# Softmax division of the second layer on ScalarE, and the order of weight splits around it

## The chip, the cores and the metric
One Trainium2 chip, 8 of its cores. Each core computes one of the 8 rows of the batch, from the same weights, with no exchange between cores. The metric is the device time of the slowest core in microseconds (us), the median of several executions. Engines of a core: TensorE (PE; its weight loads PEld), VectorE (DVE), ScalarE (ACT), GpSimd (POOL) and SyncE (SP), which here issues all DMAs.

## The reference
Six sublayers on x of 128 x 512 per core, each added to x. The second one, which the change touches most:

```python
# L0_xattn: 32 heads of 128, 8 steps of 4 heads in the kernel
x  = rmsnorm(x, ln_weight)
h_q = (x @ w_q.T);  h_k = (ctx @ w_k.T);  h_v = (ctx @ w_v.T)
score = h_q h_k^T + position_bias            # 128 x 128 per head
score = where(m, score, -inf); score = softmax(score); score = where(m, score, 0)
out = (score @ h_v) @ w_out.T
```

The others: L0_attn (weights from 4-bit codes, causal), L0_ffn (8 experts of rank 64, the top two, so two products: lora_A and lora_B), L1_attn (32 heads of width 16), L1_xattn (32 query heads of 128, 8 key heads, biases) and L1_ffn (512 x 512 and an adapter).

## The kernel before
**Layers.** `SELFATT` is L0_attn, `CROSS0` is L0_xattn (the second layer), `"moe"` is L0_ffn, `NARROW` is L1_attn, `CROSS1` is L1_xattn, `"ffn"` is L1_ffn. An attention layer runs in steps s = 0 to 7 of four heads (and two more steps that drain it).

**Blocks.** All weights come as blocks of 128 x 2048 f32 (1 MB, 1.05 million bytes), named (layer, kind, i) with kind q, k, v or o, in the fixed order `ORDER`. A step of CROSS0 uses q(s), k(s+1), o(s-2), v(s+1). SyncE loads a block in two halves into one of 5 raw slots (`weights_raw`), as soon as the slot's last reader is done. A full-precision product is made of three fast ones, so each block is split: ScalarE copies each half (128x1024) to a rounded high part (`high`, L256, `weights_split`), then VectorE (`low_vector`, L278, up to 128x1024 at once) and GpSimd (`low_gpsimd`, L270, 128x512 at once) subtract it from the raw half for the low part. `pool_tiles` says how many of a block's four tiles GpSimd takes, the rest are VectorE's. `high(task)` and `low(task)` bring their engine's own list up to `split_end(task)`, four to six blocks past the task; `hold` leaves the last ones for later. TensorE uses a block in 12 matmuls: 8 (L157), then 4 that need the low part of the input (L162).

**A step of CROSS0 on TensorE**: turn the keys, project q(s) and k(s+1), 8 matmuls of o(s-2), then in between `turn_probs(s-1)` and `turn_q(s)` (transposes, L629), 4 matmuls of o, `attend(s-1)` (L785, needs `probsT` from ScalarE), `scores(s)` (mask by L753, then L771, needs `qT` from ScalarE and `kT_step` from VectorE), project v(s+1).
**On VectorE**: `keys_of_step` (kT_step copy, L1338), `invert` (L1300 reciprocal of the exponentials' sums, L1303 times `row_any`), the product probs * inv_sum (L1311, `normalize`), splits, `row_max` (L1292, L1295), `out_low` (L1276), `values_of_step` (v_step copy, L1386, needs the v projection), splits.
**On ScalarE**: reads q (L970), copies of halves, reads k (L972), copies, `probs_back` (L977), `queries_back` (L1013), a copy, `out_high` (L995), a copy, `exps` (L986, four heads), copies. SyncE also loads a position bias of 256 KB in each step. In SELFATT ScalarE does the product instead: four 128x128 activations with inv_sum as scale (L1019).
Each engine works through its own list in order; all waits are on semaphores, so an instruction that waits holds back everything behind it on its engine.

Between layers `norm` adds `y_bank` to x, TensorE turns the centered x and ScalarE copies it back (`xT`, L961) ahead of the next product.

Of the kernel before, what the change touches and what calls it, by code (L numbers as in the profile page):

```python
# [28 lines left out]
STEPS = NH // G  # L29
# [14 lines left out]
SELFATT, CROSS0, NARROW, CROSS1 = 0, 1, 2, 3  # L44
# [64 lines left out]
def pool_tiles(n):  # L109

    layer, kind, i = ORDER[n]
    if n in CODE_NUMBER:
        return 0
    if layer == CROSS0:
        return int((kind == "o" and i < STEPS - 2) or (kind == "v" and i != 1) or (kind, i) in (("k", 0), ("k", 1)))
    return 2

# [73 lines left out]
class WeightStream:  # L191
# [67 lines left out]
    def low_gpsimd(self, pool, end, hold=0):  # L259

        for unit in self._take("pool", POOL_LOW_BEFORE[end] - hold):
# [3 lines left out]
            for task, semaphore, count in ((("moe", "a", 0), self.probs_ready, 2 * STEPS + 1),  # L265
                                           (("moe", "b", 0), self.hidden_ready, 1)):
                if n == NUMBER[task] and t == 0:
                    pool.wait_ge(semaphore, count)
# [34 lines left out]
def decoder(nc, a, out):  # L303
    with ExitStack() as ctx:
# [104 lines left out]
        def parts(layer, s):  # L409

            return HALVES if (layer, s) in TAILS else ((1, range(G)),)

        def query_parts(layer, s):
# [530 lines left out]
        def _(act):  # L944
# [88 lines left out]
            def attention(layer):  # L1033
                for s in range(STEPS + 2):
                    if 1 <= s <= STEPS and layer == SELFATT:
                        normalize(layer, s - 1)
# [91 lines left out]
            high((CROSS1, "k", 1))  # L1128
            high(("moe", "b", 0))

# [19 lines left out]
        def _(dve):  # L1150
# [154 lines left out]
            def normalize(layer, s):  # L1305
                for part, heads in parts(layer, s):
                    invert(layer, s, part, heads)
                    dve.wait_ge(inverted, inversions(layer, s, part))
                    p = heads4(probs_slot(layer, s))[:, heads.start:heads.stop]
# [30 lines left out]
            def cross_attention_step(layer, s):  # L1340
# [8 lines left out]
                if layer == CROSS0:  # L1349
                    if s >= 1:  # L1350
                        low(step_blocks(layer, s - 1)[-1])
                    for task in step_blocks(layer, s):
                        if task[1] in "qk" and task != (CROSS0, "k", 2):
                            low(task)
                if s < STEPS and layer == CROSS1:
                    for part, heads in query_parts(layer, s):
# [5 lines left out]
                                                 ALU.mult, ALU.add).then_inc(q_ready, 1)  # L1362
                    low((layer, "q", s))
                if (CROSS1, "v", 1) in step_blocks(layer, s):
                    values_back(1)
                if s < STEPS and (layer, s) != (CROSS0, 0):
                    row_max(layer, s)
                if (layer, s) == (CROSS0, 1):
                    low((CROSS0, "k", 2))
                if s >= 1:  # L1370
# [363 lines left out]
```

## Time and profile before
| | us |
|---|---|
| median of 3 runs | 411.72 (410.84 to 437.29) |
| the profiled execution | 409.74 |
| its slowest core (6), span | 408.2 |
| the other cores' spans | 398.9 to 406.4 |
| PE busy / DVE / ACT / POOL, of 408.2 | 371.2 / 289.0 / 239.7 / 117.2 |

The span is counted from a core's first instruction to its last; 1.5 us of the execution lie outside it. The 437 us run is a disturbed one. CROSS0 lies at about 136 to 258 us of core 6, moe at 258 to 276, NARROW at 276 to 320, CROSS1 from 320 on. TensorE is busy nearly all the time, so what counts is each of its pauses and who ends it. A timeline row gives start, length, engine, line, operation, out<-in, and in brackets how long the engine sat idle before and who released it.

### The profile page before, as it was taken

The page shows a single profiled execution, that of the slowest core. Times are in us where ns is not written, and L with a number is a line of the kernel's source. Part 1 is how long each engine was busy: PE and PEld are TensorE (multiplying, and loading weights), DVE is VectorE, ACT ScalarE, POOL GpSimd, SP SyncE. Part 2 cuts the span into 40 slices and gives each one's busy share as a digit, 9 for nine tenths or more (in the row PEclk, how much of TensorE's full clock was granted, in tenths as well). Part 3 has the DMA queues.
Part 4 walks back from the last instruction along what each step waited for, and adds up shares of the span by engine and source line. Part 5 has one row for each costly group of instructions (what it writes and reads, how often), then busy time and mean ns, then how long its engine had stood idle before and what let it go on. Part 6 is the DMA issues. An engine that isn't in the chain of part 4 may idle for free.

```text
span 408.2 us, 6368 instructions; the slowest of 8 cores (398.9 to 408.2 us)
## 1 busy us (share of the span) xinstructions
PE 371.2 (91%) x1681; PEld 265.9 (65%) x1681; DVE 289.0 (71%) x441; ACT 239.7 (59%) x541; POOL 117.2 (29%) x94
## 2 busy tenths in 40 slices
PE   1889999999999896899999989886989898999996
PEld 1345555555565576688888878765668567777764
DVE  0577677766466997989978888644795568887743
ACT  4002534434765786778888878562753367888530
POOL 0012111100321110221122042563870286765401
PEclk9989999999999998999999999988998999999999
DMA  6999889999988899999999967687294057980000
GB/s 147 250 307 321 237 213 282 291 226 229 231 256 254 279 316 292 318 298 300 324 291 324 337 169 277 144 209 267 41 310 166 2 157 219 263 272 20 0 2 26
DMA packets 28754, 90.49 MB, mean 222 GB/s; under 512 B 4352, under 2 KB 5120, under 8 KB 28720
## 3 DMA queue, kind: packets, MB, share of 16 engines
q1 hardware_dynamic: 28720, 90.09, 75.2%
q8 instruction: 15, 0.25, 0.3%
q14 instruction: 19, 0.16, 0.2%
HBM read 89.81 MB, written 0.26 MB: 221 GB/s over the span
## 4 chain that ended last, share of the span: by engine, by line
PE 73%; DVE 9%; DMA 7%; issue 5%; ACT 3%; SPq 1%; DVEq 0%; POOL 0%; ACTq 0%; POOLq 0%
PE proj_bank L157 13%; PE y_bank L173 8%; PE y_bank L157 7%; PE proj_bank L173 7%; PE proj_bank L162 7%; DMA weights_raw<-weights_q 5%; PE score_bank L771 5%; PE y_bank L162 4%; DVE weights_split L278 4%; PE turn_bank L629 4%; PE outT_bank L793 3%; PE probsT_bank L629 3%; PE outT_bank L785 2%; DMA weights_raw<-weights_k 2%; ACT weights_split L256 1%
## 5 line engine op out<-in xcount | busy, mean ns | idle before, releaser
L270 POOL TENSOR_TENSOR weights_split<-weights_raw,weights_split 128x512 fp32r<-128x512 f32 x65 | 94.1, 1472 | 133.7 <-DVE masked_scores L1292 72.7
L256 ACT ACTIVATE weights_split<-weights_raw 128x1024 fp32r<-128x1024 f32 x114 | 115.9, 1052 | 23.2 <-PE y_bank L162 8.6
L278 DVE TENSOR_TENSOR weights_split<-weights_raw,weights_split 128x1024 fp32r<-128x1024 f32 (+1 forms) x89 | 116.7, 1350 | 8.2 <-ACT weights_split L256 7.2
L157 PE MATMUL proj_bank<-weights_split,contextT 128*128 128x512 f32 x160 | 42.1, 404 | 2.7 <-DVE v_step L1386 1.5
L173 PE MATMUL y_bank<-weights_raw,v_step 128*128 128x512 f32 x88 | 44.5, 592 | 0.0
L157 PE MATMUL proj_bank<-weights_split,xT 128*128 128x512 f32 x144 | 38.5, 411 | 3.8 <-ACT xT L961 2.5
L157 PE MATMUL y_bank<-weights_split,outT 128*128 128x512 f32 x144 | 38.4, 410 | 1.8 <-POOL weights_split L270 1.3
L157 PEld LDWEIGHTS proj_bank<-weights_split,contextT 128*128 128x128 f32 x160 | 29.1, 188 | 11.1 <-issue 5.1
L986 ACT ACTIVATE probs<-score_bank,neg_max 128x128 f32<-128x128 f32 x74 | 26.1, 367 | 15.1 <-DVE neg_max L1295 15.0
L157 PEld LDWEIGHTS y_bank<-weights_split,outT 128*128 128x128 f32 x144 | 27.6, 194 | 9.4 <-issue 2.9
L157 PEld LDWEIGHTS proj_bank<-weights_split,xT 128*128 128x128 f32 x144 | 26.2, 192 | 9.5 <-issue 4.7
L1544 POOL TENSOR_TENSOR q_tok<-direct,crossed 128x512 f32<-128x512 f32 x9 | 11.5, 1278 | 70.5 <-DVE crossed L1253 66.8
L173 PE MATMUL proj_bank<-weights_raw,v_step 128*128 128x512 f32 x64 | 31.2, 592 | 0.0
L624 PE MATMUL proj_bank<-scales,row_choice 128*128 128x512 f32 x27 | 18.2, 674 | 11.5 <-DVE scales L1411 8.5
L977 ACT ACTIVATE probsT<-probsT_bank 128x512 f32<-128x512 f32 (+1 forms) x24 | 13.8, 575 | 25.1 <-PE probsT_bank L629 25.1
L1295 DVE TENSOR_REDUCE neg_max<-score_bank 128x4 f32<-128x512 f32 (+1 forms) x19 | 12.8, 674 | 21.0 <-PE score_bank L771 19.5
L1173 DVE SCALAR_TENSOR_TENSOR weights_raw<-weights_raw,proj_bank 128x512 f32<-128x512 int32 x27 | 18.4, 682 | 7.6 <-DMA weights_raw<-weights_q 3.8
L629 PEld LDWEIGHTS probsT_bank<-ident,probs 128*128 128x128 f32 x104 | 12.5, 144 | 15.7 <-issue 14.7
L162 PE MATMUL proj_bank<-weights_split,contextT 128*128 128x512 f32 x80 | 22.2, 399 | 0.0
L173 PEld LDWEIGHTS y_bank<-weights_raw,v_step 128*128 128x128 f32 x88 | 15.9, 190 | 9.6 <-issue 8.1
L629 PE MATMUL probsT_bank<-ident,probs 128*128 128x128 f32 x104 | 16.5, 281 | 6.0 <-DVE probs L1311 5.6
L1013 ACT ACTIVATE qT<-turn_bank 128x512 f32<-128x512 f32 x17 | 10.1, 596 | 19.3 <-PE turn_bank L629 19.3
(222 smaller groups left out, 651.3 us busy)
## 6 DMA issues: line engine op xcount, KB each, us to landing
weights_raw<-weights_q SPq DMA_DIRECT2D x50, 512.0 KB, 8.3
weights_raw<-weights_o SPq DMA_DIRECT2D x50, 512.0 KB, 7.2
weights_raw<-weights_k SPq DMA_DIRECT2D x24, 512.0 KB, 8.5
weights_raw<-weights_v SPq DMA_DIRECT2D x24, 512.0 KB, 8.9
head_mask<-in_position_bias SPq DMA_DIRECT2D x8, 256.0 KB, 9.3
head_mask<-in_scales SPq DMA_DIRECT2D x6, 256.0 KB, 8.2
kT_step<-in_scales SPq DMA_DIRECT2D x4, 256.0 KB, 9.6
weights_raw<-weights_moe_a SPq DMA_DIRECT2D x2, 512.0 KB, 6.8
```

Of the source, the lines that this page charges most:

```text
L157: pe.matmul(out, stationary(HI, kt), moving(part, kt), start=first and kt == 0 and part == HI, stop=False, skip_group_check=True)
L162: done = pe.matmul(out, stationary(LO, kt), moving(HI, kt), start=False, stop=last and kt == KT - 1, skip_group_check=True)
L173: done = pe.matmul(out, stationary(kt), moving(kt), start=first and kt == 0, stop=last and kt == KT - 1, skip_group_check=True)
L256: act.activation(self.split_tiles(n, HI, half * h, half * (h + 1)), self.raw_tiles(n, half * h, half * (h + 1)), ACT.Copy).then_inc(self.h ...
L270: pool.tensor_tensor(self.split_tiles(n, LO, t, t + 1), self.raw_tiles(n, t, t + 1), as_f32(self.split_tiles(n, HI, t, t + 1)), ALU.subtra ...
L278: dve.tensor_tensor(self.split_tiles(n, LO, a, z), self.raw_tiles(n, a, z), as_f32(self.split_tiles(n, HI, a, z)), ALU.subtract).then_inc( ...
L624: pe.matmul(bcast_bank(r), row_choice[:, row:row + 1].broadcast_to([128, 128]), scales[:, r // SCALE_ROWS, :], start=True, stop=True).then ...
L629: last = pe.transpose(bank[:, h * 128:(h + 1) * 128], tok[:, h * 128:(h + 1) * 128], ident[:])
L771: last = pe.matmul(bank[:, h * 128:(h + 1) * 128], qT[:, h, :], keys, start=not masks, stop=True, skip_group_check=True)
L977: act.activation(probsT[:, cols_of(heads)], turned_probs(layer, s, part)[0][:, cols_of(heads)], ACT.Copy)\
L986: last = act.activation(probs_slot(layer, s)[:, h * S:(h + 1) * S], src[:, h * S:(h + 1) * S], ACT.Exp, bias=neg_max[:, slot(layer, s), h: ...
L1173: dve.scalar_tensor_tensor(raw, raw.bitcast(I32), 8.0, row, ALU.subtract, ALU.mult)\
```

## The change
Three things. (1) In CROSS0, steps 0 to 6, the product probs * inv_sum goes from VectorE (one 128x512 tensor_tensor) to ScalarE (four 128x128 activations at the top of the next step); VectorE still makes inv_sum. Step 7 stays as it was. (2) GpSimd gets no tile of block ("moe","b",0); VectorE takes its first half too; GpSimd's wait for `hidden_ready` moves to the next block, (NARROW,"q",0). ScalarE's `high(("moe","b",0))` ahead of the norm of NARROW is gone, so its two copies fall to the `high` behind that norm. (3) VectorE's splits stand elsewhere in the first steps: in CROSS0 steps 0 and 1 the `low` calls for q and k are gone (and `hold=1` for k 2), so these splits come later; in CROSS1 steps 0 and 1 `low(q)` stands behind `row_max`.

```diff
-    return 2
+    return 2 * ((layer, kind) != ("moe", "b"))
...
-                                           (("moe", "b", 0), self.hidden_ready, 1)):
+                                           ((NARROW, "q", 0), self.hidden_ready, 1)):
...
+        def normalized_by_scalar(layer, s):
+            return layer == SELFATT or (layer == CROSS0 and s < STEPS - 1)
...
-                    if 1 <= s <= STEPS and layer == SELFATT:
+                    if 1 <= s <= STEPS and normalized_by_scalar(layer, s - 1):
                         normalize(layer, s - 1)
...
             high((CROSS1, "k", 1))
-            high(("moe", "b", 0))
...
                     invert(layer, s, part, heads)
+                    if normalized_by_scalar(layer, s):
+                        continue
...
-                        if task[1] in "qk" and task != (CROSS0, "k", 2):
+                        if task[1] in "qk" and s >= 2:
                             low(task)
...
-                    low((layer, "q", s))
+                    if s >= 2:
+                        low((layer, "q", s))
...
+                if layer == CROSS1 and s < 2:
+                    low((layer, "q", s))
                 if (layer, s) == (CROSS0, 1):
-                    low((CROSS0, "k", 2))
+                    low((CROSS0, "k", 2), hold=1)
```

ScalarE, a step of CROSS0 before, from the exponentials on:

```order
L986 ACTIVATE probs,exp_sum<-masked_scores,neg_max 128x128 x4
L256 ACTIVATE weights_split<-weights_raw 128x1024 x2
L970 ACTIVATE q_tok<-proj_bank,factor 128x512
L256 ACTIVATE weights_split<-weights_raw 128x1024 x2
L972 ACTIVATE k_tok<-proj_bank 128x512
L256 ACTIVATE weights_split<-weights_raw 128x1024 x2
L977 ACTIVATE probsT<-probsT_bank 128x512
L1013 ACTIVATE qT<-turn_bank 128x512
```

The same place now:

```order
L989 ACTIVATE probs,exp_sum<-masked_scores,neg_max 128x128 x4
L256 ACTIVATE weights_split<-weights_raw 128x1024 x2
L1022 ACTIVATE probs<-probs,inv_sum 128x128 x4
L973 ACTIVATE q_tok<-proj_bank,factor 128x512
L256 ACTIVATE weights_split<-weights_raw 128x1024 x2
L975 ACTIVATE k_tok<-proj_bank 128x512
L256 ACTIVATE weights_split<-weights_raw 128x1024 x2
L980 ACTIVATE probsT<-probsT_bank 128x512
L1016 ACTIVATE qT<-turn_bank 128x512
```

The four products stand between the copies and the read of q; all that follows in the step is queued behind them and behind their wait for inv_sum.

VectorE, CROSS0 steps 0 to 1 before (from the first row maximum):

```order
L1295 TENSOR_REDUCE neg_max<-masked_scores 128x4
L278 TENSOR_TENSOR weights_split<-weights_raw,weights_split 128x512
L278 TENSOR_TENSOR weights_split<-weights_raw,weights_split 128x1024 x3
L1338 COPY kT_step<-turn_bank 128x512
L1300 RECIPROCAL inv_sum<-exp_sum 128x4
L1303 TENSOR_SCALAR inv_sum<-inv_sum,row_any 128x4
L1311 TENSOR_TENSOR probs<-probs,inv_sum 128x512
```

and now:

```order
L1297 TENSOR_REDUCE neg_max<-masked_scores 128x4
L278 TENSOR_TENSOR weights_split<-weights_raw,weights_split 128x512
L278 TENSOR_TENSOR weights_split<-weights_raw,weights_split 128x1024
L1342 COPY kT_step<-turn_bank 128x512
L1302 RECIPROCAL inv_sum<-exp_sum 128x4
L1305 TENSOR_SCALAR inv_sum<-inv_sum,row_any 128x4
L278 TENSOR_TENSOR weights_split<-weights_raw,weights_split 128x1024 x4
```

Two splits of 128x1024 moved from ahead of the reciprocal to behind it, and the product left.

ScalarE between moe and NARROW before, from the read-back of the second keys of CROSS1:

```order
L1005 ACTIVATE kT_all<-turn_bank,bias_k 128x128 x4
L256 ACTIVATE weights_split<-weights_raw 128x1024 x4
L961 ACTIVATE xT<-turn_bank 128x256
L961 ACTIVATE xT<-score_bank 128x256
L256 ACTIVATE weights_split<-weights_raw 128x1024 x2
```

and now:

```order
L1008 ACTIVATE kT_all<-turn_bank,bias_k 128x128 x4
L256 ACTIVATE weights_split<-weights_raw 128x1024 x2
L964 ACTIVATE xT<-turn_bank 128x256
L964 ACTIVATE xT<-score_bank 128x256
L256 ACTIVATE weights_split<-weights_raw 128x1024 x4
```

Two of the four copies ahead of `xT` now stand behind it.

## Rows read from the trace of the kernel before
**Rows 1.** The cores: span from first to last instruction, mean granted clock
```profile
core 1: 404.8 us, clock 0.972
core 6: 408.2 us, clock 0.979
```
**Rows 2.** Windows, core 6: length, busy us per engine (instructions), PEclk, DMA share, GB/s
```profile
core 6: us, PE busy (x) PEld busy (x) DVE busy (x) ACT busy (x) POOL busy (x), PEclk, DMA share, GB/s
192.00:208.00 16.00, 16.00 (x86) 13.42 (x85) 13.76 (x19) 12.49 (x23) 3.47 (x3) 1.00 0.99 317
282.00:284.00 2.00, 2.00 (x6) 1.60 (x5) 1.38 (x3) 0.00 (x0) 1.44 (x1) 0.51 0.78 317
```
**Rows 3.** Timeline, core 6, TensorE: two neighbouring steps of CROSS0
```profile
204.96 1.05 PE L771 MATMUL score_bank<-kT_step,qT 128*128 128x128 f32 x8
...
218.34 1.05 PE L785 MATMUL outT_bank<-probsT,v_step 128*128 128x128 f32 x8
...
219.47 1.05 PE L771 MATMUL score_bank<-kT_step,qT 128*128 128x128 f32 x8
```
**Rows 4.** Timeline, core 6, ScalarE, the same step
```profile
212.17 0.69 ACT L970 ACTIVATE q_tok<-proj_bank,factor 128x512 f32<-128x512 f32 x1 [0.85 <-PE proj_bank L162]
...
214.92 0.60 ACT L972 ACTIVATE k_tok<-proj_bank 128x512 f32<-128x512 f32 x1 [0.17 <-PE proj_bank L162]
...
217.31 0.58 ACT L977 ACTIVATE probsT<-probsT_bank 128x512 f32<-128x512 f32 x1
```
**Rows 5.** Timeline, core 6, VectorE, the same step
```profile
208.93 0.69 DVE L1386 COPY v_step<-proj_bank 128x512 f32<-128x512 f32 x1 [0.66 <-PE proj_bank L162]
...
212.48 0.69 DVE L1311 TENSOR_TENSOR probs<-probs,inv_sum 128x512 f32<-128x512 f32 x1
```
**Rows 6.** Timeline, core 6, ScalarE: the four products of a SELFATT step
```profile
42.62 1.28 ACT L1019 ACTIVATE probs<-probs,inv_sum 128x128 f32<-128x128 f32 x4 [0.38 <-DVE inv_sum L1300]
```
**Rows 7.** Timeline, core 6, TensorE: CROSS0 steps 1 and 2
```profile
156.15 1.08 PE L629 MATMUL probsT_bank<-ident,probs 128*128 128x128 f32 x4 [3.94 <-DVE probs L1311]
...
159.79 1.05 PE L771 MATMUL score_bank<-kT_step,qT 128*128 128x128 f32 x8
...
168.32 2.11 PE L157 MATMUL proj_bank<-weights_split,contextT 128*128 128x512 f32 x8 [1.46 <-DVE v_step L1386]
...
175.98 1.05 PE L771 MATMUL score_bank<-kT_step,qT 128*128 128x128 f32 x8
```
**Rows 8.** Timeline, core 6, VectorE: splits of step 0, products of steps 1, 2, 6
```profile
149.42 4.76 DVE L278 TENSOR_TENSOR weights_split<-weights_raw,weights_split 128x512 fp32r<-128x512 f32 x4
...
169.19 0.69 DVE L1311 TENSOR_TENSOR probs<-probs,inv_sum 128x512 f32<-128x512 f32 x1
...
184.87 0.69 DVE L1311 TENSOR_TENSOR probs<-probs,inv_sum 128x512 f32<-128x512 f32 x1
...
243.09 0.69 DVE L1311 TENSOR_TENSOR probs<-probs,inv_sum 128x512 f32<-128x512 f32 x1
```
**Rows 9.** Timeline, core 6, TensorE: CROSS0 step 7
```profile
243.92 0.63 PE L629 MATMUL probsT_bank<-ident,probs 128*128 128x128 f32 x4 [1.06 <-DVE probs L1311]
...
245.75 1.05 PE L785 MATMUL outT_bank<-probsT,v_step 128*128 128x128 f32 x8
```
**Rows 10.** Timeline, core 6, TensorE: moe's second product, NARROW's first
```profile
271.69 3.65 PE L157 MATMUL y_bank<-weights_split,outT 128*128 128x512 f32 x8 [1.30 <-POOL weights_split L270]
...
281.25 3.06 PE L157 MATMUL proj_bank<-weights_split,xT 128*128 128x512 f32 x8 [2.46 <-ACT xT L961]
284.11 1.72 PE L162 MATMUL proj_bank<-weights_split,xT 128*128 128x512 f32 x4
```
**Rows 11.** Timeline, core 6, ScalarE: the last copy ahead of xT
```profile
279.77 1.06 ACT L256 ACTIVATE weights_split<-weights_raw 128x1024 fp32r<-128x1024 f32 x1 [0.20 <-DMA weights_raw<-weights_q]
```
**Rows 12.** Timeline, core 1, TensorE: NARROW's first product there
```profile
278.23 2.09 PE L157 MATMUL proj_bank<-weights_split,xT 128*128 128x512 f32 x8 [0.43 <-ACT xT L961]
```
**Rows 13.** Timeline, core 6, TensorE: CROSS1 step 1
```profile
334.11 0.63 PE L629 MATMUL probsT_bank<-ident,probs 128*128 128x128 f32 x4 [0.61 <-DVE probs L1311]
...
339.00 2.06 PE L157 MATMUL proj_bank<-weights_split,xT 128*128 128x512 f32 x8 [1.03 <-DVE v_all L1402]
```

## The prediction
> **What bounds the kernel now.** I read first the spans of the cores [rows 1], then the windows of the second layer (CROSS0) [rows 2], then TensorE's timeline for its pauses, and last what the engine that ends each pause did before it. In a middle stretch of CROSS0 TensorE is busy 16.00 of 16.00 us, VectorE 13.76, ScalarE 12.49, and the DMA engines 0.99 [rows 2]. A step lasts 14.5 us there (the scores of two neighbouring steps start at 204.96 and 219.47 [rows 3]). So the middle steps are TensorE's, and there is nothing to win in them. Its pauses lie at the edges: 3.94 us for the product of probabilities in step 1 and 1.46 us for v_step in step 2 [rows 7], 1.06 in step 7 [rows 9], 1.30 for GpSimd's split and 2.46 for xT around moe [rows 10], 0.61 and 1.03 in CROSS1 [rows 13]. The change aims at all of these; the question is what it costs in the middle.
>
> **The middle steps: a loop through ScalarE.** I count from the end of a step's scores (206.01 = 204.96 + 1.05 [rows 3]). VectorE's inverse sum is there when its product could start, at 212.48 [rows 5], 6.47 us later: it first copies v_step, which waits for TensorE's v projection (the 0.66 idle at 208.93 [rows 5]), so dropping VectorE's 0.69 us product doesn't make the inverse earlier. ScalarE's products can start only then. Four of them lasted 1.28 us in the first layer [rows 6], and the next instruction starts some 0.1 before the last ends: 1.18. Then the old list: from the read of q at 212.17 to probsT at 217.31 it took 5.14 us, of which 0.17 was waiting [rows 4]: 4.97. probsT takes 0.58 and about 0.1 to reach TensorE: 0.7. From attend at 218.34 to the end of the scores at 220.52 is 2.18 [rows 3]. Sum 6.47 + 1.18 + 4.97 + 0.7 + 2.18 = 15.5 us, against TensorE's own 14.5. Before, the read of q did not wait for the inverse, and ScalarE even idled 0.85 us ahead of it [rows 4]. So ScalarE's order becomes the bound, and each middle step (3 to 4, 4 to 5, 5 to 6) gets 1.0 us longer, with a pause ahead of attend: +3.0. Bounds a step: 0 if ScalarE's idle time hides the products (a rival below), 1.3 if the 0.17 of waiting stays and a hand-over costs 0.1 more; I take 1.0, from the rows as they stand.
> The Trainium skill (VectorE: DVE Perf Modes, the section on the TRN2 errata) says that an SBUF-source instruction of ScalarE costs 224 cycles plus its elements at 1.2 GHz, so that many small tiles pay the fixed part each time; this speaks against four pieces of 128. By it four take an estimated 1.17 us, and the trace's 1.28 for them is close; the loop would be 0.1 shorter.
>
> **The first steps.** Step 0: VectorE's four splits at 149.42 took 4.76 us [rows 8]; two of 128x1024 go, about 1.17 each, so the inverse (155.3 before: the pause's end at 156.15 less the product and 0.1) is ready at 153.0. Products until 154.3, TensorE turns them at 154.4 instead of 156.15 [rows 7]. ScalarE then still reads q and k (1.1 us) before probsT, so attend starts at 156.0 and the scores end at 158.2, against 160.84 before (159.79 + 1.05): 2.6 us early, part of it because a turn of 1.08 us [rows 7] was at a lowered clock (0.63 in step 7 [rows 9]). Step 1 to 2: the product stood 8.35 us behind the scores (169.19 [rows 8] less 160.84); VectorE now has no late split in front of its maximum, I take 0.9 off: 7.45. With 1.18 + 4.9 + 0.7 + 2.2 the loop is 16.4, the old distance was 16.2 (177.03 less 160.84 [rows 7]), v_step's 1.46 wait going for it. Early by 2.4. Step 2 to 3: there VectorE also splits small_w, and its product stood 7.84 us behind (184.87 less 177.03 [rows 7, 8]); loop 7.84 + 1.18 + 4.97 + 0.7 + 2.18 = 16.9, +2.4. So the lead is spent at step 3. Step 7: inverse at 243.09 [rows 8], products to 244.3, read of q 0.6, two copies 1.9, probsT and hand-over 0.7: attend at 247.5 instead of 245.75 [rows 9]: +1.75. What is late next: nothing behind it, since the last steps of CROSS0 go by TensorE again. CROSS0 in all: -2.4 + 2.4 + 3.0 + 1.75 = +4.75, and +0.2 for one more split of about 1.2 us on VectorE in its last step, most of it covered by the 8 matmuls of the last o.
>
> **Around moe.** The second product of moe waited 1.30 us for GpSimd, which begins this block only when the gate is done; now VectorE has split it long before. -1.3. Its 8 matmuls took 3.65 us instead of 2.1 as for 8 at full clock [rows 7, 10]: -1.6 if the clock holds. ScalarE's xT stood behind a copy that waited for its DMA until 279.77 [rows 11]; now xT comes first: the 2.46 us pause goes. Behind it the granted clock was 0.51 [rows 2], which is 1.2 GHz against 2.4, and the 12 matmuls took 3.06 + 1.72 for about 2.1 + 1.05 [rows 10]: -1.6. Sum -7.0; nothing is owed for the two copies behind xT, as ScalarE idles there (0.00 busy from 282 to 284 [rows 2]). If the clock falls all the same, only -3.8.
>
> **CROSS1.** row_max goes ahead of a split of about 1.8 us, and values_back too: the pauses 0.61 and 1.03 [rows 13] go: -1.6. The splits have the 8 matmuls behind them as cover; without it they cost back the same 1.6.
>
> **Sum.** +4.95 - 7.0 - 1.6 = -3.7: core 6 from 408.2 to 404.5. But core 6 has most of the moe pauses: core 1, at 404.8 [rows 1], waited only 0.43 for xT, at full clock [rows 12]. It pays +4.95 and gets back 1.6 + 0.4: 407.7 at most. The slowest core is then between 404.5 and 407.7, I take 406.1. With the 1.54 outside the span: 407.6, against 409.74 for this execution. That execution is 2.0 below the median of the runs and 1.1 below the next; I add 1 and give 408.5, about 0.8% less than 411.72.
>
> **Rivals.**
> *ScalarE hides the products* (faster). It idles 3.5 of 16 us [rows 2], more than 1.18. If the wait for the inverse falls into that idle time, the middle stays at 14.5, step 2 is 4.1 early (2.6 and the 1.46), step 7's pause goes too: -5.0 in CROSS0, -13.6 in all on core 6, less on the others: about 399.5. Against it: the idle lies ahead of the exponentials and of the reads, and the loop above runs through it. The Trainium skill (Perfetto Trace Analysis, Identifying the Most-Contended Engine) would say so as well: the engine with the highest occupancy is the one to work on, and ScalarE is not it. By that rule the time is this rival's.
> *Late weights on ScalarE's loop* (slower than before). The DMA is at 0.99 [rows 2], and a step's four blocks and its position bias, 4.46 million bytes, take 14.1 us at 317 GB/s. In the step of [rows 4] no copy waited, but one did before xT [rows 11]. Now such a wait would add to the loop in full. At 0.65 us in each of five steps (3 to 7) the gain is gone; at 1.2 it is 408.5 + 6 = 414.5. Against it: the step is longer now, so the DMA has more time.
> *The clock falls in the new pauses.* In step 3 TensorE pauses 2.4 us, in step 7 twice about 1.4. After 3.94 the clock was down (1.08 for a turn of 0.6 [rows 7]), after 1.46 not (2.11 for 8 [rows 7]). If it falls both times and around moe, I take 1.5 each for the first two: 411.5.
>
> **Chances.** My forecast 0.62 (own range 405 to 411), hidden products 0.14, late weights 0.12, clock 0.12. The range goes from 400 to 413: it takes in half of the first rival, all of the clock's and the mild end of late weights. A measurement here tells about 2% from no change, 403.5 to 420: faster 0.12 (most of the first rival), same 0.85, slower 0.03.
>
> **What would show it.** Middle steps of CROSS0 at 15.5 us with a pause of 1.0 ahead of attend (L785), released by probsT, and 2.4 in step 3; ScalarE's products waiting for inv_sum. Step 1's turn at 154.4 with a pause near 2.2 instead of 3.94. No wait for GpSimd or for xT around moe, PEclk 1.0 there. No wait for v_all in CROSS1. Middle steps of 14.5 us, or pauses that a DMA ends, would prove me wrong.

## The result, and the profile after

| | before | after |
|---|---|---|
| median of 20 runs each, side by side | 410.17 | 413.54 |
| ratio, after to before (95% interval) | | 1.0063 (1.0032 to 1.0094) |
| forecast | | 408.5 (400 to 413) |

The kernel became 0.6% slower; the forecast was 0.8% faster. In some executions of every version a die or both get a lower clock, as cores 2 and 3 did in the profiled one behind NARROW (granted 0.88 from 320 us on), and in the batches of experiments 5 to 12 the kernel before had a core at 0.913 or less in every run, so there I compare the cores whose mean granted clock is 0.965 or more (below: at full clock).

The cores after (before: [rows 1]):

```profile
core 1: 408.0 us, clock 0.987
core 2: 413.8 us, clock 0.957
...
core 6: 405.3 us, clock 0.986
```

Core 6, the slowest before, gained 2.9 us. But the six cores at full clock have 407.1 on average, all eight before had 403.3. The table shows where it went: from TensorE's timeline of each core I took the start of CROSS0 (its first product with xT), the ends of the scores of its steps, and the starts of the last o, of moe's block b, of NARROW's small product and of its o. Means over the eight cores, in the last row after over the six, us:

| stage | before | after | difference | forecast (core 6) |
|---|---|---|---|---|
| start of CROSS0 to scores of step 1 | 24.4 | 23.2 | -1.2 | -2.6 |
| scores of step 1 to 2 | 15.9 | 17.6 | +1.7 | +0.2 |
| scores of step 2 to 3 | 14.9 | 17.0 | +2.1 | +2.4 |
| steps 4 to 6 | 43.7 | 46.5 | +2.7 | +3.0 |
| step 7 | 12.9 | 14.7 | +1.8 | +1.75 |
| last o to block b | 16.9 | 16.3 | -0.6 | -1.1 |
| block b to NARROW's small product | 11.6 | 8.6 | -3.0 | -5.7 |
| small product to NARROW's o | 31.4 | 32.3 | +0.8 | 0 |
| NARROW's o to the end | 90.9 | 90.6 | -0.4 | -1.6 |

(The difference of a row is rounded by itself. Between step 7 and the last o lie 7.1 in both.) They add up to +4.0; CROSS0 started 0.3 earlier by chance. That is, but for 0.1, the 3.8 between the cores.

**The middle.** TensorE, core 6 [rows 3]:

```profile
202.12 1.13 PE L788 MATMUL outT_bank<-probsT,v_step 128*128 128x128 f32 x8 [0.73 <-ACT probsT L980]
203.32 1.05 PE L774 MATMUL score_bank<-kT_step,qT 128*128 128x128 f32 x8
...
217.58 1.13 PE L788 MATMUL outT_bank<-probsT,v_step 128*128 128x128 f32 x8 [0.71 <-ACT probsT L980]
218.78 1.05 PE L774 MATMUL score_bank<-kT_step,qT 128*128 128x128 f32 x8
```

ScalarE and VectorE there [rows 4, 5]:

```profile
210.83 1.28 ACT L1022 ACTIVATE probs<-probs,inv_sum 128x128 f32<-128x128 f32 x4 [1.15 <-DVE inv_sum L1305]
...
216.86 0.58 ACT L980 ACTIVATE probsT<-probsT_bank 128x512 f32<-128x512 f32 x1
```

```profile
210.51 0.23 DVE L1305 TENSOR_SCALAR inv_sum<-inv_sum,row_any 128x4 f32<-128x4 f32 x1
```

A step lasts 218.78 - 203.32 = 15.46, with 0.7 of pause ahead of attend. The products wait 1.15 for the inverse, take 1.28, and probsT comes 6.03 after they start. The loop closes: from the end of the scores (204.37) to the products 6.46 (forecast 6.47), to probsT 6.03 (6.15), to attend 0.72 (0.7), to the end of the next scores 2.25 (2.18). The windows say the same [rows 2]:

```profile
core 6: us, PE busy (x) PEld busy (x) DVE busy (x) ACT busy (x) POOL busy (x), PEclk, DMA share, GB/s
...
204.00:220.00 16.00, 15.29 (x83) 12.63 (x82) 11.86 (x15) 13.61 (x26) 2.54 (x2) 1.00 0.99 294
```

ScalarE is busy 13.61 of 16.00 us, idle 2.4, and still it ends the pause of every step.

**The first steps**, core 6 [rows 7]:

```profile
150.29 0.63 PE L632 MATMUL probsT_bank<-ident,probs 128*128 128x128 f32 x4 [2.25 <-ACT probs L1022]
...
151.83 2.05 PE L788 MATMUL outT_bank<-probsT,v_step 128*128 128x128 f32 x8 [0.33 <-ACT probsT L980]
...
154.10 1.53 PE L774 MATMUL score_bank<-kT_step,qT 128*128 128x128 f32 x8
...
171.04 1.05 PE L774 MATMUL score_bank<-kT_step,qT 128*128 128x128 f32 x8
```

The pause is 2.25 instead of 3.94, and then attend takes 2.05 and the scores 1.53 where they take 1.13 and 1.05 at full clock. On core 1 the scores of step 1 came early and step 2 lost it all. ScalarE, then TensorE, core 1:

```profile
168.41 1.06 ACT L256 ACTIVATE weights_split<-weights_raw 128x1024 fp32r<-128x1024 f32 x1 [0.56 <-DMA weights_raw<-weights_o]
170.57 1.06 ACT L256 ACTIVATE weights_split<-weights_raw 128x1024 fp32r<-128x1024 f32 x1 [1.10 <-DMA weights_raw<-weights_o]
171.53 0.58 ACT L980 ACTIVATE probsT<-probsT_bank 128x512 f32<-128x512 f32 x1
```

```profile
172.26 1.13 PE L788 MATMUL outT_bank<-probsT,v_step 128*128 128x128 f32 x8 [3.08 <-ACT probsT L980]
```

Two copies wait for their transfers, 1.66 us in all, and probsT is behind them.

**Step 7 and the last o**, core 6: TensorE [rows 9], and VectorE ahead of the last row.

```profile
244.81 0.63 PE L632 MATMUL probsT_bank<-ident,probs 128*128 128x128 f32 x4 [1.64 <-ACT probs L1022]
...
247.76 1.13 PE L788 MATMUL outT_bank<-probsT,v_step 128*128 128x128 f32 x8 [0.81 <-ACT probsT L980]
...
260.12 1.16 PE L162 MATMUL y_bank<-weights_split,outT 128*128 128x512 f32 x4 [0.88 <-DVE outT L1278]
```

```profile
253.94 5.69 DVE L278 TENSOR_TENSOR weights_split<-weights_raw,weights_split 128x1024 fp32r<-128x1024 f32 x3
259.56 0.41 DVE L1278 TENSOR_TENSOR outT<-outT_bank,outT 128x256 fp32r<-128x256 f32 x1
```

ScalarE and GpSimd at that time:

```profile
253.41 2.00 ACT L256 ACTIVATE weights_split<-weights_raw 128x1024 fp32r<-128x1024 f32 x2
...
254.23 8.77 POOL L270 TENSOR_TENSOR weights_split<-weights_raw,weights_split 128x512 fp32r<-128x512 f32 x4 [13.04 <-DVE probs L1315]
```

Three splits took 5.69, where three of 1.22 take 3.6: by themselves 1.22, 2.32 and 2.32. Before, there were two here (1.22 and 1.88). It is not a wait for ScalarE's copies, as I expected ahead of experiment 8: the second of them ended at 255.41, the third split began at 257.32. GpSimd was at its own splits from 254.23 on. In all eight cores of this trace a split of 128x1024 took 1.21 to 1.23 whenever GpSimd had none of its own running (392 of them), and 2.08 in the median, up to 2.32, where GpSimd's covered more than half of it (148). `out_low` stands behind the three, 2.2 later than without this. The 0.88 is on every core.

**moe** [rows 10], core 6: no wait for GpSimd or xT, full clock.

```profile
273.44 2.09 PE L157 MATMUL y_bank<-weights_split,outT 128*128 128x512 f32 x8
...
279.17 2.09 PE L157 MATMUL proj_bank<-weights_split,xT 128*128 128x512 f32 x8
```

**NARROW's end**, the four L643 (now L646) matmuls ahead of o, on core 0 before and on core 6 after:

```profile
308.59 1.17 PE L643 MATMUL proj_bank<-causal,identR 128*128 128x512 f32 x4
```

```profile
312.63 2.05 PE L646 MATMUL proj_bank<-causal,identR 128*128 128x512 f32 x4
314.48 2.50 PE L157 MATMUL y_bank<-weights_split,outT 128*128 128x512 f32 x8
```

Before, one core in eight went through here at full clock (30.2 us from the small product to o, the others 31.3 to 32.6), after none (31.5 to 32.6).

**CROSS1** [rows 13]. TensorE, and VectorE's product that it waits for, with GpSimd beside it:

```profile
340.91 0.63 PE L632 MATMUL probsT_bank<-ident,probs 128*128 128x128 f32 x4 [1.39 <-DVE probs L1315]
```

```profile
339.27 1.50 DVE L1315 TENSOR_TENSOR probs<-probs,inv_sum 128x512 f32<-128x512 f32 x1
```

```profile
335.80 7.34 POOL L270 TENSOR_TENSOR weights_split<-weights_raw,weights_split 128x512 fp32r<-128x512 f32 x4 [2.10 <-ACT weights_split L256]
```

The pauses of 0.61 and 1.03 are gone; one of 1.39 came at the next turn. The product that it waits for was as slow before, but TensorE came later to it:

```profile
341.16 0.18 DVE L1300 RECIPROCAL inv_sum<-exp_sum 128x4 f32<-128x4 f32 x1
341.44 1.49 DVE L1311 TENSOR_TENSOR probs<-probs,inv_sum 128x512 f32<-128x512 f32 x1
```

From the end of the scores to this turn TensorE took 5.7 before (337.97 to 343.68) and 6.0 after (334.90 to 340.91).

### The profile page after: what moved, and what is told of

Its sections match the earlier page's. It is cut to its first block, busy times and chain, and to the rows that moved or that the text cites. A ratio compares the mean times of both kernels' runs of the same rounds, so it can differ in the third digit from the quotient of the medians.

```text
span 415.7 us, 6387 instructions; the slowest of 8 cores (405.3 to 415.7 us)
## 1 busy us (share of the span) xinstructions
PE 381.5 (92%) x1681; PEld 274.3 (66%) x1681; DVE 283.4 (68%) x435; ACT 248.4 (60%) x569; POOL 115.4 (28%) x92
## 4 chain that ended last, share of the span: by engine, by line
PE 66%; DVE 11%; DMA 9%; ACT 7%; issue 6%; DVEq 0%; POOL 0%; ACTq 0%; SPq 0%; POOLq 0%
PE y_bank L173 9%; PE proj_bank L157 9%; PE proj_bank L173 7%; PE y_bank L157 6%; DVE weights_split L278 5%; PE score_bank L774 5%; PE proj_bank L162 5%; PE outT_bank L796 3%; PE y_bank L162 3%; DMA weights_raw<-weights_v 3%; PE turn_bank L632 3%; DMA weights_raw<-weights_o 3%; PE probsT_bank L632 3%; ACT weights_split L256 3%; PE proj_bank L627 2%
## 5 line engine op out<-in xcount | busy, mean ns | idle before, releaser
L270 POOL TENSOR_TENSOR weights_split<-weights_raw,weights_split 128x512 fp32r<-128x512 f32 x63 | 92.4, 1492 | 144.9 <-DVE masked_scores L1294 74.2
L256 ACT ACTIVATE weights_split<-weights_raw 128x1024 fp32r<-128x1024 f32 x114 | 116.4, 1054 | 19.4 <-PE y_bank L162 9.6
L278 DVE TENSOR_TENSOR weights_split<-weights_raw,weights_split 128x1024 fp32r<-128x1024 f32 (+1 forms) x90 | 115.2, 1311 | 10.3 <-ACT weights_split L256 9.2
L173 PE MATMUL y_bank<-weights_raw,v_step 128*128 128x512 f32 x88 | 46.0, 611 | 0.0
L157 PE MATMUL y_bank<-weights_split,outT 128*128 128x512 f32 x144 | 39.2, 418 | 0.3 <-ACT outT L998 0.2
L989 ACT ACTIVATE probs<-score_bank,neg_max 128x128 f32<-128x128 f32 x74 | 26.2, 369 | 14.8 <-DVE neg_max L1297 14.7
L157 PEld LDWEIGHTS y_bank<-weights_split,outT 128*128 128x128 f32 x144 | 29.1, 204 | 7.4 <-issue 1.1
L1022 ACT ACTIVATE probs<-probs,inv_sum 128x128 f32<-128x128 f32 x60 | 19.3, 396 | 13.8 <-DVE inv_sum L1305 10.7
L627 PE MATMUL proj_bank<-scales,row_choice 128*128 128x512 f32 x27 | 18.4, 680 | 7.6 <-DVE scales L1418 7.4
L632 PEld LDWEIGHTS probsT_bank<-ident,probs 128*128 128x128 f32 x104 | 13.3, 147 | 14.8 <-issue 13.2
L162 PE MATMUL y_bank<-weights_split,outT 128*128 128x512 f32 x72 | 21.9, 428 | 0.9 <-DVE outT L1278 0.9
L632 PE MATMUL probsT_bank<-ident,probs 128*128 128x128 f32 x104 | 16.9, 287 | 5.8 <-ACT probs L1022 4.0
## 6 DMA issues: line engine op xcount, KB each, us to landing
head_mask<-in_position_bias SPq DMA_DIRECT2D x8, 256.0 KB, 11.6
```

Source lines behind the costliest of these rows:

```text
L157: pe.matmul(out, stationary(HI, kt), moving(part, kt), start=first and kt == 0 and part == HI, stop=False, skip_group_check=True)
L162: done = pe.matmul(out, stationary(LO, kt), moving(HI, kt), start=False, stop=last and kt == KT - 1, skip_group_check=True)
L173: done = pe.matmul(out, stationary(kt), moving(kt), start=first and kt == 0, stop=last and kt == KT - 1, skip_group_check=True)
L256: act.activation(self.split_tiles(n, HI, half * h, half * (h + 1)), self.raw_tiles(n, half * h, half * (h + 1)), ACT.Copy).then_inc(self.h ...
L270: pool.tensor_tensor(self.split_tiles(n, LO, t, t + 1), self.raw_tiles(n, t, t + 1), as_f32(self.split_tiles(n, HI, t, t + 1)), ALU.subtra ...
L278: dve.tensor_tensor(self.split_tiles(n, LO, a, z), self.raw_tiles(n, a, z), as_f32(self.split_tiles(n, HI, a, z)), ALU.subtract).then_inc( ...
```

## Experiments

**1 to 4: the parts by themselves.** The first has part 1 alone on the kernel before (the diff is in the section on the change); the second is the changed kernel with

```diff
...
-            return layer == SELFATT or (layer == CROSS0 and s < STEPS - 1)
+            return layer == SELFATT
...
```

the third has part 2 alone (`pool_tiles`, the wait, the `high` that goes), the fourth part 3 alone (the `low` calls).

> Part 1 alone: ScalarE makes the products of CROSS0 steps 0 to 6, all else as before. Theory (the loop through ScalarE, with the measured steps of the changed kernel): middle steps 15.46 instead of 14.5, so +2.9 in three; step 2 to 3 +2.1; step 7 +1.75; and in steps 0 and 1 VectorE still makes its splits ahead of the inverse, so the products start when they did and take 0.6 longer there, and the reads of q and k stand behind them: +1.5 to +3. Sum +8 to +10: 418 to 420. Rival (the moved splits are what hurts in the first steps, by late transfers, and the products cost only the middle and step 7): +4.7, 415.

> The changed kernel with the products back on VectorE in all steps of CROSS0; the block of moe and the later splits stay changed. Theory (the loop): middle steps 14.5 again with no pause ahead of attend, step 7 as before, the turn in step 1 at about 17.3 us behind the start of CROSS0 instead of 17.9; around moe and in CROSS1 the same as in the changed kernel. 404 to 406, faster than before by about 1.2%. Rival (the later splits free the raw slots later, so the weights come late and steps 1 to 3 are not shorter): 407.5, and copies of ScalarE that wait for DMA in steps 2 and 3.

> Part 2 alone: GpSimd takes no tile of the block (moe, b), ScalarE's two copies of it move behind the norm of NARROW; all else as before. Theory: the time from the last o of CROSS0 to the block b is 0.6 shorter (1.3 of the wait for GpSimd less 0.9 for out_low behind one more split), from b to the small product of NARROW 8.6 instead of a mean of 11.6 over the cores, and NARROW gives 0.8 back because TensorE's clock is low at its end: -2.8, 407.4. Rival (the gain is only that of the one core that I read, the others have next to none): 409.5. If the 0.9 pause at the last o of CROSS0 is missing here, it belongs to another part.

> Part 3 alone: the splits of q and k in steps 0 and 1 of CROSS0 come later, and in CROSS1 steps 0 and 1 the split of q stands behind row_max; products on VectorE. Theory: the pause of 3.94 in step 1 of CROSS0 becomes about 1.6, step 2 ends about 2 us earlier, CROSS1 gains 0.35: -2, 408. Rival (late weights, as above): step 2 to 3 loses what step 1 gains, 410.

| | median, us | ratio to before (interval) | all cores at full clock: runs, median us | mean of cores at full clock | to scores of step 3 | steps 4 to 6 | step 7 | last o to b | b to small product |
|---|---|---|---|---|---|---|---|---|---|
| before | 408.27 | | 26 of 28: 408.2 | 402.8 | 55.2 | 43.7 | 12.9 | 16.9 | 11.6 |
| products only | 416.95 | 1.024 (1.019 to 1.029) | 4 of 6: 416.9 | 412.4 | 59.9 | 46.4 | 14.7 | 17.3 | 10.9 |
| without products | 409.37 | 0.997 (0.993 to 1.002) | 2 of 12: 404.4 | 399.4 | 53.5 | 43.5 | 12.9 | 17.4 | 8.6 |
| moe only | 405.01 | 0.991 (0.988 to 0.994) | 9 of 12: 404.0 | 400.7 | 55.0 | 43.6 | 12.9 | 17.7 | 8.5 |
| order only | 412.05 | 0.997 (0.993 to 1.001) | 5 of 12: 407.2 | 401.7 | 55.1 | 43.6 | 12.9 | 17.2 | 10.3 |

(Stages of before are those of the first profile; those of products only are of its six cores at full clock.) What follows: the products alone cost 2.4% by the ratio and 2.1% in the runs at full clock, what the loop says (+8 to +10), half of it in the first three steps: there the splits still stand ahead of the inverse, and the four activations come on top. Core 0 of that run:

```profile
153.91 1.08 PE L632 MATMUL probsT_bank<-ident,probs 128*128 128x128 f32 x4 [4.53 <-ACT probs L1022]
```

So the rival (+4.7) falls. Without them CROSS0's steps take 110.0 us against 119.0 in the changed kernel. I expected 404 to 406 for this run: its two executions at full clock took 403.4 and 405.5, but the ratio of 0.997 misses it; in ten of the twelve some core was at 0.961 or less (before, in one of 28). Whether the kernel brings that on was not tried.

The moe part is worth 0.9% alone, and its 0.88 pause is there too. From b to the small product it took 8.5, as expected. From the last o to b it took 17.7, not the 0.6 less than 16.9 that I expected: behind the pauses of 0.88 and 0.79 the clock fell on five of its eight cores (17.8 to 19.4) and stayed on three (16.5). NARROW gave nothing back (31.4 from the small product to o, as before).

The order alone is worth nothing that the interval can tell: it brings step 1 forward (21.6 from CROSS0's start instead of 24.4) and loses 2.7 by the next step, as the rival says. Core 1 of that run, ScalarE and TensorE:

```profile
162.70 1.06 ACT L256 ACTIVATE weights_split<-weights_raw 128x1024 fp32r<-128x1024 f32 x1 [1.37 <-DMA weights_raw<-weights_k]
...
167.38 1.06 ACT L256 ACTIVATE weights_split<-weights_raw 128x1024 fp32r<-128x1024 f32 x1 [1.85 <-DMA weights_raw<-weights_o]
```

```profile
170.33 2.04 PE L785 MATMUL outT_bank<-probsT,v_step 128*128 128x128 f32 x8 [2.72 <-ACT probsT L977]
```

**5: one copy behind probsT.** In the changed kernel:

```diff
...
-                                high(task)
+                                high(task, hold=int(layer == CROSS0 and task[1] == "k" and s >= 2))
...
```

> The changed kernel, but in CROSS0 from step 2 on ScalarE leaves one of the two copies behind the read of k for later, so that it stands behind probsT and qT instead of ahead of them. Theory (TensorE waits because probsT stands at the end of ScalarE's list, behind the products): the list ahead of probsT is 0.95 shorter, so the middle steps go from 15.46 to 14.5 and the pause of 0.73 ahead of attend is gone; steps 3 and 7 win 0.95 each, -4.8 in all against the changed kernel, which puts it 0.6% below the kernel before: 406. Rival (the wait for the inverse sums alone sets the loop, or a copy made later is late for the split that needs it): the middle stays at 15.5, 411.

ScalarE and TensorE, core 0:

```profile
207.30 1.28 ACT L1022 ACTIVATE probs<-probs,inv_sum 128x128 f32<-128x128 f32 x4 [1.11 <-DVE inv_sum L1305]
...
211.44 1.05 ACT L256 ACTIVATE weights_split<-weights_raw 128x1024 fp32r<-128x1024 f32 x1
212.38 0.58 ACT L980 ACTIVATE probsT<-probsT_bank 128x512 f32<-128x512 f32 x1
```

```profile
213.11 1.13 PE L788 MATMUL outT_bank<-probsT,v_step 128*128 128x128 f32 x8
```

The products wait for the inverse as before (1.11), but probsT now comes 5.08 after their start and attend has no pause. Middle steps 14.6 on all cores; step 2 to 3 15.9 instead of 17.0; scores of step 1 to 2 15.6 instead of 17.6. Step 7 stays at 14.8, against my expectation: it reads no k, so no copy was moved there. So the wait for the inverse alone doesn't set the step: with it as it was, one copy less between the products and probsT gave the middle back. The cores at full clock had 400.9 on average; those of the changed kernel, in another batch, 407.0; those of the kernel before, beside this run, 401.8. That puts it 0.2% below the kernel before, where I expected 0.6%. (The ratio was 0.967, to runs at low clock; it isn't used.)

**6 and 7: half of each transfer.** On the changed kernel, and on the order alone, in `load` (the second 256 KB of each transfer of 512 KB is left out, and that part of a slot keeps old data; lines further down are three higher):

```diff
...
+                if layer == CROSS0 and i < STEPS - 1:
+                    z = a + 1
+                    to = self.raw_tiles(n, a, z)
                 sp.dma_start(to, self.dram[layer, kind][i, :, a * TILE:z * TILE]) ...
```

> The changed kernel, with only half of each transfer for CROSS0's blocks 0 to 6 (every second 256 KB is left out; the rest of a slot keeps old data, so the output isn't the reference's). Theory (late weights hold ScalarE's copies in steps 1 to 3 on most cores): no copy of ScalarE waits for a DMA in CROSS0, the time from the start of CROSS0 to the end of the scores of step 3 is 55.0 on every core (9.7 + 12.0 + 16.5 + 16.8) instead of 56.3 to 58.9; middle steps still 15.46. About 2.6 less than the changed kernel: 408. Rival (the spread of the first steps has another cause, such as the clock): the spread of 56.3 to 58.9 stays.

> Part 3 alone (later splits, products on VectorE), with only half of each transfer for CROSS0's blocks 0 to 6, as in the run before (the output isn't the reference's). Theory (late weights ate what the later splits won): step 1 at 11.4 as with full transfers, steps 1 to 2 at 15.3 to 16.5 instead of 16.7 to 20.1, step 3 at 14.5; 51.5 from the start of CROSS0 to the end of the scores of step 3 instead of a mean of 55.2; about 404. Rival (VectorE's own list is what makes step 2 long): 16.7 and more stays on all cores, 407.

Order alone: core 1 again, ScalarE's copies don't wait, and attend has no pause.

```profile
163.47 1.99 ACT L259 ACTIVATE weights_split<-weights_raw 128x1024 fp32r<-128x1024 f32 x2
165.37 0.59 ACT L980 ACTIVATE probsT<-probsT_bank 128x512 f32<-128x512 f32 x1
```

```profile
166.38 1.05 PE L788 MATMUL outT_bank<-probsT,v_step 128*128 128x128 f32 x8
```

Step 1 to 2 is 15.3 to 15.8 on all cores (18.5 on average with full transfers, 16.7 to 20.1), and the scores of step 3 end 51.6 after the start of CROSS0, not 55.1; median 404.03. On the changed kernel step 1 to 2 is 16.5 on the six cores at full clock (with full transfers 17.6 on average, up to 19.8). Step 1 gains too: 22.3 on average, not 23.2, and 21.7 on the three of these six cores on which the clock stays up behind the pause. The middle steps are 15.5 where the clock stays up, and step 3 ends at 55.7 to 56.7, where I expected 55.0 on every core. The rest of that is the clock: on core 3, for instance,

```profile
187.36 1.76 PE L791 MATMUL outT_bank<-probsT,v_step 128*128 128x128 f32 x8 [2.11 <-ACT probsT L983]
```

So late weights took back what the later splits won, 3.6 us there and 1.4 here. In both kernels the DMA share is 0.94 or more from the start of CROSS0 to step 3 (cores 1 and 6, stretches of 8 us). Whether the weights come late because the step comes earlier, or because later splits free the slots later, these runs don't tell apart.

**8 and 9: out_low ahead of the splits**, on the moe part alone, the second a repeat:

```diff
...
-                        if task[1] in "qk" and task != (CROSS0, "k", 2):
+                        if task[1] in "qk" and task != (CROSS0, "k", 2) and s < STEPS:
...
-                    low((layer, "o", s - 2))
+                    low((layer, "o", s - 2), hold=int((layer, s) == (CROSS0, STEPS)))
...
+            low((CROSS0, "o", STEPS - 2))
             dve.wait_ge(gate_exped, 1)
```

> Part 2 alone, as in e3_moe, and VectorE makes out_low of the last step of CROSS0 ahead of the two splits of the block (moe, b); one split of the next block goes into the wait for the gate. Theory: the pause of 0.88 in the last o of CROSS0 came from these splits, which waited for ScalarE's copies; it goes, the gate gets 0.3 later, and the clock stays up on the cores where it fell behind that pause (8 matmuls in 3.76 on two cores). -0.6 to -1.5 against e3_moe: 403. Rival (add_y behind the splits becomes late instead): the norm of moe starts as late as before, 404.5.

> The kernel of e8_moe_outlow once more, since the chip gave all cores a lower clock in that job. Theory: the pause of 0.88 in the last o is gone at full clock too, and the clock stays up behind it on all cores; ratio to before 0.985 to 0.99 (e3_moe: 0.991). Rival (the norm of moe starts as late as before): 0.991.

Ratios 0.995 (0.991 to 0.999) and 0.994 (0.989 to 0.999), both sides at low clock: nothing on top of the moe part's 0.991, and less than the 0.985 to 0.99 that I expected of the repeat. The pause in the last o is gone, and the rival is right: on the two cores of 9's trace at full clock last o to b takes 19.0 and 19.2, more than the 17.7 of the moe part. Experiments 10 to 12 show why.

**10 to 12.** The tenth is the changed kernel with experiment 5's copy, `s < STEPS - 2` in `normalized_by_scalar`, and the edit of 8; the eleventh is experiment 2 with the edit of 8; the twelfth repeats 5.

> The changed kernel with three repairs: one copy of ScalarE behind probsT as in e5_copy_behind, the product of step 6 on VectorE again so that step 7 doesn't wait for ScalarE, and out_low of the last step ahead of the splits of (moe, b) as in e8_moe_outlow. Theory (each of the three is a place where the changed kernel waits, at 1.0 a middle step and more in step 3, 1.8 in step 7, 0.9 in the last o): middle steps 14.6, step 7 at 12.9 instead of 14.7, no pause in the last o; 8 us less than the changed kernel, ratio to before 0.985. Rival (transfers take back what the steps gain): 0.995.

> The changed kernel without ScalarE's products, with out_low of the last step ahead of the splits of (moe, b). Theory: as e10_mixed but step 1 to 2 shows late weights on some cores (up to 4 us); 0.985 to 0.992. Rival (ScalarE's products are worth something in the first steps even so): e10_mixed is faster than this by over 1 us.

> The kernel of e5_copy_behind once more, beside runs of before at the same clock. Theory: ratio 0.993 to 0.998 (the changed kernel: 1.006), with step 7 still at 14.8. Rival (the list ahead of probsT is not what cost): 1.006.

| | all cores at full clock: runs, median us | mean of cores at full clock | to scores of step 3 | steps 4 to 6 | step 7 | last o to b |
|---|---|---|---|---|---|---|
| before, beside them | 0 of 17 | 401.5 | | | | |
| 10, mixed | 5 of 6: 404.7 | 400.5 | 54.3 | 43.7 | 13.0 | 18.4 |
| 11, no products, out_low first | 4 of 5: 403.7 | 399.5 | 53.0 | 43.6 | 12.9 | 19.0 |
| 12, copy behind | 2 of 7: 406.2 | 401.4 | 54.3 | 43.7 | 14.8 | 17.3 |

Beside them no run of before had full clock on all cores, so their ratios (0.967 and 0.964 for 10 and 11, none for 12) mix clock and kernel. The cores at full clock tell more: 10, 11 and 12 lie 0.2%, 0.5% and nothing below before, each less than I expected (1.5%, 0.8 to 1.5%, 0.2 to 0.7%). The stages: step 7 goes back to 13.0 once VectorE makes the product of step 6, and the middle is at 14.6, both as expected. The out_low edit turned two pauses into one. TensorE, core 5 of 11, then core 0 of 12, which doesn't have the edit:

```profile
255.76 0.41 PE L656 MATMUL turn_bank<-ident,centered 128*128 128x128 f32 x2 [1.87 <-DVE centered L1195]
...
259.34 3.76 PE L157 MATMUL proj_bank<-weights_split,xT 128*128 128x512 f32 x8
```

```profile
255.73 1.16 PE L162 MATMUL y_bank<-weights_split,outT 128*128 128x512 f32 x4 [0.95 <-DVE outT L1278]
...
259.04 0.41 PE L656 MATMUL turn_bank<-ident,centered 128*128 128x128 f32 x2 [0.79 <-DVE centered L1195]
...
261.67 2.09 PE L157 MATMUL proj_bank<-weights_split,xT 128*128 128x512 f32 x8
```

VectorE and GpSimd on core 5 of 11: two splits, 4.22 where two alone take 2.4, now stand ahead of the addition to x, with GpSimd at its own until 253.39.

```profile
250.24 4.22 DVE L278 TENSOR_TENSOR weights_split<-weights_raw,weights_split 128x1024 fp32r<-128x1024 f32 x2
254.39 0.68 DVE L1188 SCALAR_TENSOR_TENSOR x_stream<-y_bank,x_stream 128x512 f32<-128x512 f32 x1
```

```profile
246.59 6.80 POOL L270 TENSOR_TENSOR weights_split<-weights_raw,weights_split 128x512 fp32r<-128x512 f32 x4 [11.27 <-DVE probs L1315]
```

0.95 and 0.79 became 1.87, and behind it the clock is down: 3.76 for 8 instead of 2.09. It fell behind that pause on every core that had full clock with this edit, the two of 9 and all sixteen of 10 and 11. And 11 is not slower than 10: ScalarE's products bring nothing in the first steps either.

The fastest version whose interval shows it is the moe part alone, 0.9%. Means of the cores at full clock, each less that of before in its own batch, are -2.1 us for it, -3.4 for experiment 2 (moe part and later splits) and -1.1 for the later splits alone; with the out_low edit -0.6 and +0.1 for the moe part (8 and 9), -2.0 for 11. So the later splits seem to add about 1.3 to the moe part, and the out_low edit to take as much back or more. Whether the slowest core, which is what counts, gains as much stays open: experiment 2 had two runs at full clock.

## Why the prediction was wrong

**The middle steps: right.** 15.5 forecast, 15.46 measured, with the wait for inv_sum and a pause ahead of attend (0.7, not 1.0). Term by term it came as summed, and experiment 5 shows that the list ahead of probsT is part of what sets the step. Step 2 to 3 (16.9 forecast, 17.0) and step 7 (+1.75, +1.8) too. The Trainium skill (Perfetto Trace Analysis, Identifying the Most-Contended Engine) sends one to the engine with the highest occupancy. The trace differs: ScalarE, busy 13.61 of 16.00 us and second to TensorE, set the time of TensorE's steps.

**The first steps: the failed step.** "Step 0: ... the scores end at 158.2 ... 2.6 us early" and "Early by 2.4" after step 2. The turn came as forecast (17.94 after the start of CROSS0 on core 6, 19.63 before, so 1.7 early; forecast 1.75). But I took full clock behind a pause of 2.25; on core 6 it fell, and attend and scores took 1.4 more: 1.0 early. With half of each transfer, the cores on which the clock stayed up were 2.7 early: so the clock and, on some cores, weights that came late for the copies ahead of the exponentials are what the forecast left out. And step 1 to 2, forecast 16.4, was 16.5 on core 6 but 17.6 on average and up to 19.8: transfers, which I had as a rival only for steps 3 to 7, were the next thing that was late, as experiments 6 and 7 show. The mean lead after step 2 was not 2.4 but -0.5.

**Around moe: right mechanism, term mis-sized.** -7.0 was core 6's; of the 5.7 of it that lie behind the start of b it got 5.4 (13.97 from b to the small product became 8.6). But the waits for xT and the clock behind them differ by core: before, that stretch took 10.0 to 14.0, mean 11.6. A typical core won 3.0, not 5.7. I even wrote that core 6 has most of these pauses, and that core 1 would be at 407.7 at most; it is at 408.0. I should have made that the forecast, as core 6 was the slowest by these very pauses, not by the kernel's making. (It would still have been under the time before, so the first steps and the terms below miss too.)

**"+0.2 for one more split": mis-sized.** I held it covered by the 8 matmuls of the last o and took it at 1.2. It and the one ahead of it took 2.32 each beside GpSimd's splits, and it costs a pause of 0.88 on every core; last o to b won only 0.6 of 1.1.

**NARROW: not forecast**, +0.8, TensorE at low clock at its end on all cores. Why it is lower after than before was not tried. Part of it can be chance: one kernel in two executions, experiments 5 and 12, had means of 31.9 and 31.4 here.

**CROSS1: failed.** -1.6 forecast, -0.4 measured. The two pauses went, but I left out what is late next: the split moved behind row_max now stands ahead of the next inverse, which comes 4.1 after the scores and not 3.2, and the product behind it takes 1.5, as it did before, when TensorE was not yet there to wait. The 8 matmuls, which I named as cover, were not enough: 1.39 of pause at the next turn.

**The rivals.** Hidden products: refuted. Late weights: right in kind, in another place. The clock in the new pauses: it fell after 2.25 (core 6) and 2.11 (above), not after 2.08 on core 6 in step 3. That rival's 411.5 also leaves out the 3.2 that it would cost core 6 around moe, by the -3.8 instead of -7.0 above it. The sum: the steps' errors are 2.4 (CROSS0, of which 2.9 in its first two rows, less what the others came out under), 2.7 (moe), 0.5 (last o to b), 0.8 (NARROW) and 1.2 (CROSS1), 7.6 in all; less the 0.3 by which CROSS0 started earlier, that is within 0.2 the way from -3.7 to +3.8. The base hid some of the miss: the kernel before took 410.17 over 20 runs, not 411.72, so most of the 1 us that I added for it was not owed.

## What to carry to other kernels

Look at the chain of an engine between a result and the instruction that the bound engine waits for, not at its idle time: moving 1.2 us of work onto an engine that idled 3.5 of 16 us cost 1.0 in each step, and moving one copy out of that chain gave it back. Where the transfers are at 0.99, as here, look for time won on the engines in one step to come back as a wait for weights in the next; with half the bytes it did not (more slots were not tried). Read a term that only the slowest core shows on all cores before it goes into the sum, since the next profile has another slowest core. Price a VectorE instruction by whether GpSimd works beside it at that moment.

## What was not expected of the hardware

VectorE's product of 128x512, both inputs in SBUF, took 0.69 us with GpSimd idle and 1.50 while GpSimd was at its splits: over all cores of both traces from CROSS0 on, 0.69 in the 144 cases without and 1.48 to 1.52 in the 24 with GpSimd beside it. Before, core 6, the product of CROSS1's step 0:

```profile
333.27 0.69 DVE L1311 TENSOR_TENSOR probs<-probs,inv_sum 128x512 f32<-128x512 f32 x1
```

```profile
326.09 6.99 POOL L270 TENSOR_TENSOR weights_split<-weights_raw,weights_split 128x512 fp32r<-128x512 f32 x4
334.55 2.52 POOL L270 TENSOR_TENSOR weights_split<-weights_raw,weights_split 128x512 fp32r<-128x512 f32 x2 [1.47 <-ACT weights_split L256]
```

It lies in GpSimd's idle 1.47; after, the same product fell under GpSimd's splits and took 1.51. The Trainium skill (SBUF — State Buffer, Who interferes with whom) says that a VectorE instruction with two SBUF inputs contends with a GpSimd instruction that reads SBUF; the trace agrees, with 0.8 us for one product and 1.1 for a split of 128x1024 (2.32 instead of 1.22). The granted clock also differs between cores of one execution: behind pauses of 0.86 and 0.79 core 1 of the moe part took 3.76 for 8 matmuls, core 6 of the same run, behind 0.88 and 0.79, 2.08.
